# The last mixing product in single precision, without high and low parts

### What does this kernel compute?

```python
# x: (4, 96, 32, 32)
x = x + experts(x)                       # top 2 of 8 experts for each pixel
...
x1 = conv1(group-normalized x)           # 96 -> 24 channels
x_0, x_05, x_1 = 8 channels each
ifrft = abs(frft2d(Fre_out, -angle))     # 8 channels
x_1o  = irfft2(complex(mo * cos(po), mo * sin(po)))   # 8 channels
x_0o  = conv_0(x_0)                      # 8 channels
out   = x + conv2(concat([x_0o, ifrft, x_1o]))        # 24 -> 96 channels
```

### Which lines change?

The values and the matrix are no longer split. ScalarE's two copies of `mix`, VectorE's subtraction, the three loads and the two steps that made `c2b_parts` go, with their semaphores; one load of the matrix stays. The turns read `mix` itself, 16 channels wide with a stride of 32 elements, and the product contracts over 16 rows in plain single precision (`F32`). `mix_t` changes its type and moves, and the buffers behind it move up.

```diff
-        mix_parts = part(tail_parts, 0, [W, PARTS])
-        mix_f32 = part(tail_parts[:, :].bitcast(F32), 0, [W, PARTS])
-        c2b_parts = part(tail_parts, W * PARTS, [C], PARTS)
-        mix_t = part(tail_parts, W * PARTS + C, [W, P], PARTS)
+        mix_t = part(tail_parts[:, :].bitcast(F32), 0, [W, P], 2 * CH)
...
-                                   ("c2a", c2a_sb, conv2_t[0:CH, :])) + tuple(
-                                       ("c2b", c2b_sb[n * 2 * CH:(n + 1) * 2 * CH, :], conv2_t[CH:3 * CH, :]) for n in range(3)):
+                                   ("c2a", c2a_sb, conv2_t[0:CH, :]), ("c2b", c2b_sb, conv2_t[CH:3 * CH, :])):
...
-            act.wait_ge(ld["c2b"], 3 * 16)
-            act.activation(c2b_parts, c2b_sb, ACT.Copy).then_inc(c2b_high, 1)
...
-            act.wait_ge(mix_ready, 1)
-            high = mix_parts[:, :, 0:2 * CH].rearrange("p w c -> p c w")
-            act.activation(high, mix, ACT.Copy).then_inc(mix_high, 1)
-            act.activation(mix_parts[:, :, 4 * CH:PARTS].rearrange("p w c -> p c w"), mix, ACT.Copy).then_inc(mix_high, 1)
...
-                               ps[0:PARTS, 4 + g % 4, :], ACT.Copy).then_inc(mixt_copied, 1)
+                               ps[0:2 * CH, 4 + g % 4, :], ACT.Copy).then_inc(mixt_copied, 1)
...
             keep_warm(5, 4)
-            pe.wait_ge(mix_high, 2)
-            pe.wait_ge(mix_low, 1)
-            pe.wait_ge(c2b_high, 2)
+            pe.wait_ge(mix_ready, 1)
+            pe.wait_ge(ld["c2b"], 16)
...
-                    last = pe.transpose(ps[0:PARTS, 4 + g % 4, i * P:(i + 1) * P], mix_f32[:, g * GW + i, :], ident)
+                    last = pe.transpose(ps[0:2 * CH, 4 + g % 4, i * P:(i + 1) * P], mix[:, :, g * GW + i], ident)
...
-                mm(ps[0:C, g % 4, :], c2b_parts, mix_t[:, g * GW:(g + 1) * GW, :].rearrange("c w p -> c (w p)")).then_inc(fin_ready, 1)
+                mm(ps[0:C, g % 4, :], c2b_sb, mix_t[:, g * GW:(g + 1) * GW, :].rearrange("c w p -> c (w p)")).then_inc(fin_ready, 1)
...
-            dve.wait_ge(c2b_high, 1)
-            at = slice(2 * 2 * CH, PARTS)
-            dve.tensor_tensor(c2b_parts[at, :], c2b_sb[at, :], c2b_parts[at, :], ALU.subtract).then_inc(c2b_high, 1)
...
-            dve.wait_ge(mix_high, 1)
-            dve.tensor_tensor(mix_parts[:, :, 2 * CH:4 * CH], mix.rearrange("p c w -> p w c"), mix_parts[:, :, 0:2 * CH],
-                              ALU.subtract).then_inc(mix_low, 1)
```

More of the change, by code:

```diff
@@ L51 @@
 FCH = CH // C4
-PARTS = 3 * 2 * CH
 F32, F32R, BF16, I32, U32 = (mybir.dt.float32, mybir.dt.float32r, mybir.dt.bfloat16, mybir.dt.int32, mybir.dt.uint32)
@@ L186, in program @@
         tail_at = 2 * TOK - X_EARLY + TOP * W * C + 4 * NCH * P + 9 * NCH * P
-        tail_r = W * PARTS + C + TOK
+        tail_r = TOK
         tail, tail_parts, tail_rest = early(("tail", [128, tail_at], F32), ("tail_parts", [128, tail_r], F32R),
@@ L341, in program @@
         c2a_sb = more([C], CH)
-        c2b_sb = more([C], PARTS)
+        c2b_sb = more([C], 2 * CH)
         fold1 = more([C], CH)
@@ L385, in program @@
             sem("mag2_ready"), sem("mag_ready"), sem("ratio_ready"), sem("atan_ready"), sem("pha_ready"))
-        c2b_high, mix_high, mix_low = sem("c2b_high"), sem("mix_high"), sem("mix_low")
         lin_ready, lin_added = sem("lin_ready"), sem("lin_added")
```

### Where does the old version spend its time?

The page is one execution under the profiler, slowest core; times in us unless marked ns, Lnnn a source line. Parts: engine busy times, 40 slices in busy tenths (PEclk is TensorE's granted clock), DMA queues, the critical chain, the costliest instruction groups (busy, mean ns, idle before and its releaser), DMA issues.

```text
span 562.6 us, 10165 instructions
## 1 busy us (share of the span) xinstructions
PE 489.5 (87%) x2795; PEld 430.1 (76%) x2796; DVE 398.4 (71%) x619; ACT 200.5 (36%) x484; POOL 213.4 (38%) x242
## 2 busy tenths in 40 slices
PE   0777284689999999999999999999999996888786
PEld 0766284469889999999999999999999984575643
DVE  4898968966777777777777777777777741954854
ACT  0466355523333333333233333333333312434244
POOL 0413416222434444433444444443344217984000
PEclk9999887579999999999999999999999999789999
DMA  8500680268687876666676666666667436300003
GB/s 226 175 1 1 144 195 2 96 164 196 183 211 188 223 205 196 201 198 204 183 210 201 198 196 203 197 202 188 202 204 201 136 96 209 126 2 0 1 0 112
DMA packets 57680, 85.43 MB, mean 152 GB/s; under 512 B 8324, under 2 KB 48900, under 8 KB 57430
## 3 DMA queue, kind: packets, MB, share of 16 engines
q1 hardware_dynamic: 48964, 49.83, 32.5%
q0 software_dynamic: 7952, 35.23, 21.3%
q10 hardware_dynamic: 738, 0.05, 0.1%
HBM read 42.84 MB, written 10.13 MB: 94 GB/s over the span
## 4 chain that ended last, share of the span: by engine, by line
PE 71%; DVE 14%; DMA 8%; ACT 3%; issue 3%; SPq 1%; DVEq 0%
PE ps L862 65%; PE ps L986 4%; DMA hoods<-turn 4%; DMA k_early<-in_const 2%; DMA tail<-mixed 1%; DVE stats L1222 1%; DVE turn L1353 1%; SPq L481 1%; DVE whole_parts L1424 1%; PE ps L1189 1%; DMA mixed<-loop_sb,dst_idx 1%; DVE hood L1506 1%; DVE hood L1272 1%; DVE tail L1516 1%; PE ps L929 1%
## 5 line engine op out<-in xcount | busy, mean ns | idle before, releaser
L862 PE MATMUL ps<-wt_parts,hood_parts 128*128 x852 | 184.2, 352 | 1.5 <-ACT loop_sb L745 0.7
L862 PEld LDWEIGHTS ps<-wt_parts,hood_parts 128*128 128x128 f32 x852 | 142.6, 189 | 3.4 <-issue 2.9
L1458 DVE STREAM_TRANSPOSE ps<-hood 128x896 f32<-128x896 f32 x70 | 128.5, 1836 | 12.8 <-DMA hood<-hood 6.7
L579 POOL DMA_INDIRECT mixed<-loop_sb,dst_idx x71 | 69.9, 985 | 166.1 <-DVE loop_sb L1464 162.1
L745 ACT ACTIVATE loop_sb<-ps 128x384 f32<-128x384 f32 x71 | 34.8, 490 | 211.2 <-PE ps L862 211.2
L1468 DVE COPY loop_sb<-ps 128x384 f32<-128x384 f32 x71 | 39.5, 557 | 64.6 <-PE ps L986 64.5
L862 PEld LDWEIGHTS ps<-w_sb,loop_sb 128*128 128x128 f32 x426 | 58.6, 191 | 19.6 <-issue 1.0
L862 PE MATMUL ps<-wt_high,hood_parts 128*128 x284 | 72.3, 336 | 0.0
L574 POOL DMA_INDIRECT hood<-hoods,src_idx x48 | 46.8, 975 | 49.8 <-DMA hood<-hood 21.6
L862 PE MATMUL ps<-w_sb,loop_sb 128*128 x426 | 57.2, 270 | 0.7 <-DVE loop_sb L1468 0.7
L862 PE MATMUL ps<-wt_whole,loop_sb 128*128 x142 | 57.3, 484 | 0.0
(11 more groups left out here) (249 smaller groups left out, 648.6 us busy)
## 6 DMA issues: line engine op xcount, KB each, us to landing
hood<-hood SPq DMA_DIRECT2D x188, 112.0 KB
hood<-loop_sb SPq DMA_DIRECT2D x92, 112.0 KB
hoods<-turn SPq DMA_DIRECT2D x4, 1164.0 KB, 17.0
tail<-mixed SPq DMA_DIRECT2D x8, 384.0 KB, 6.2
arena<-in_x SPq DMA_DIRECT2D x4, 384.0 KB, 6.6
w_sb<-in_w SPq DMA_DIRECT2D x1, 1152.0 KB, 15.1
hood<-in_x SPq DMA_DIRECT2D x1, 1152.0 KB, 7.3
out<-hood SPq DMA_DIRECT2D x6, 192.0 KB, 2.2
```

The costliest lines, as they stand in the source:

```text
L579: pool.indirect_dma_start(mixed[:, :], bass.IndirectOffsetOnAxis(ap=dst_idx[:, t:t + 1], axis=0), res[:, t % RING, :], None).then_inc(scat ...
L862: return pe.matmul(o, lhsT, rhs, start=first, stop=last, **more)
L1458: dve.transpose(turned.rearrange("p (k i t) -> p t k i", k=KC, t=QUART), quarters_sb[s % TURN].rearrange("p (t j k) -> p t k j", t=QUART, ...
```

### What were the times without the change?

| what | us |
|---|---|
| median of three runs | 564.62 |
| profiled execution, its own time | 564.4 |
| its span | 562.6 |
| TensorE busy (share of the span) | 489.5 (87%) |
| VectorE, ScalarE, GpSimd busy | 398.4, 200.5, 213.4 |
| granted TensorE clock, 470 to 490 | 0.83 |
| granted TensorE clock, 548 to 551 and 551 to 560 | 1.00 |

### What happened to the run time?

Slower: a run takes 1.3% more time than it did.

The kernel became slower: 570.12 us (median of four runs, 569.31 to 572.57) against 563.25 us beside it, a ratio of 1.0134 with a 95% interval of 1.0095 to 1.0172. The profiled execution took 569.31 us, with a span of 567.5 us.

What follows compares the result with a forecast made beforehand. It took the chain of waits through TensorE to bound the kernel's end: first product near 552.1, rounds to 558.1, products to 561.6, add to 562.3, a sum of +2.7 us; predicted 567.2 us, range 563.5 to 570.5.

Steps and rivals of the forecast that it cites:

- the head: Last stage before the first turn: copies and subtraction go, but queued warm-up products let TensorE start only about 0.8 us earlier.
- +2.7 us: End of the kernel: the last add ends at 562.3 instead of 559.6, from a shorter head and a slower pace.
- the strongest way to a clearly slower time: Last 10 us: busier, longer products get TensorE's lower clock, nearly twice as long, about 576 us; slower by over 1% 0.20.
- The contraction over 16 rather than 48 rows saves nothing there.: Last-stage products: fewer contraction rows do not shorten a plain single-precision product, two records and 0.88 us.
- The 16 turns: Start of the last stage: they stay at 1.9 us, since 128 columns pass each time, whatever the width turned.
- A round: Last stage, four rounds of product and turns: 0.95 + 0.55 = 1.5 us each with a handover, to 558.1.
- A product: Last stage, 512 columns in plain single precision: two records of 0.44 us, 0.88 us; four after the rounds, to 561.6.

### Why was the prediction wrong?

**The main cause.** The change lengthened the last stage by 7.0 us (15.1 to 22.1 us, from the first warm-up record to the end), and the larger part of that is TensorE's clock: in both traces of the change it fell from 1.00 to 0.50, the higher to the lower of the engine's two levels (2.4 and 1.2 GHz), inside the fourth of four rounds of turns and products, and the last four products took about 1.7 us each instead of 0.86. It fell because the plain single-precision products contract over 16 rows: with the same products padded to 128 rows the clock stayed at 1.00 and the stretch was 16.4 us (about 1.1 us of that difference is a shorter handover between turns and products, last section). The sum by runs:

- the head: -0.9 us. With the split left out and a one-pass product on the 16 rounded rows, the stretch was 14.2 us (15.1 before).
- two records instead of one: +3.5 us. With the split kept and its 48 rows multiplied in plain single precision, the clock stayed at 1.00 and the stretch was 18.6 us.
- the clock: 22.1 - (18.6 - 0.9) = +4.4 us, the difference that is left. The trace of the change gives it too: the fourth round was 2.62 instead of 1.57 us, and from the start of the last four products to the last add it was 7.1 us instead of 3.6 in the run with 48 rows, together 4.5 us.

**The step that failed.** The prediction took +2.7 us as the likeliest case, with the clock at 1.00 to the end: its sum had no term for the clock, and it gave the lower clock only as the strongest way to a clearly slower time. That way is what the traces of the change show; the missing term is the 4.4 us, and the kernel lost 6.9 us (570.12 against 563.25). The sum without it, +2.7, is close to what the runs give without it: 3.5 - 0.9 = +2.6 us.

**The reason given for that way was wrong.** It said that the busier, longer products would bring the clock down. With the same plain products padded to 128 rows by zeros in the matrix and ones in the channels, TensorE was as busy and the clock stayed at 1.00, as it did with 48 rows. Nor was it the gaps between turns and products: with 48 rows a round took 1.58 us, with 16 rows 1.57. Wide products put between the 16-row ones put the fall off from the fourth product to the end of the seventh, and did not prevent it. So it is the two-record products on few rows, one after another, that went before the fall, not load. The size given, twice the last 10 us for about 576 us, was too large because the first three rounds still ran at the full clock.

**"The contraction over 16 rather than 48 rows saves nothing there."** Right for the length of a product (a round of 1.57 us against 1.58), and that was where the prediction stopped: it priced the rows by time and did not ask what they do to the clock. TensorE had no idle microsecond in the records before the fall, so "busy" in a profile did not mean that the clock was safe. The Trainium skill's page "TensorE: Matmul & The Clock Gate", in "HAM oscillation — how this bites in real kernels", puts the falls in its kernel down to waits for DMA in which TensorE idles. This trace shows a fall without such a wait: 2.00 of 2 us were busy at 1.00 ahead of it, and 1.00 of 1 us in the microsecond in which the clock fell.

**What held.** The head: forecast 0.8 us earlier, measured 0.9, since the queued warm-up records and not the copies then set the first turn. The 16 turns: 1.91 us as forecast. A round: forecast 1.5 us, measured 1.57 at full clock. A product: forecast 0.88 us, measured 0.86, by the spacing of the last adds in the padded run. The Trainium skill's page "FP8 and Floating Point Precision", section "TensorE Precision Notes", counts four passes for true single precision; 0.86 us for 512 columns at the higher level agrees, being 4.0 cycles a column.

**What stays open.** The two measurements of the change, 1.0134 and 1.0083, agree where their intervals overlap, 1.0095 to 1.0118, which is some 5.4 to 6.6 us; the trace's 7.0 us lies a little above. The clock's fall was seen in the two executions that have a trace; it may come later, or not at all, in some others. The runs with 128 and with 48 rows have one trace each; for their other executions only the times speak, which fit no fall. Why few rows bring the clock down, and what sets the moment, is not shown.

### What carries over to other kernels?

Price a change of precision on TensorE by the number of records and by the time of one: a 512-column product went from one record (0.25 us at most where four followed each other in the kernel before, their weight loads at 556.61 to 557.36) to two of 0.43 us, +3.5 us in this stage. Then ask how much of the array the longer product leaves unused: where long products on few rows follow each other, look at the granted clock of that stretch, whatever the busy share says. Filling the rows up with zeros in the matrix gave most of the loss back here: 16.4 us for the stage instead of 22.1. A split into parts that stacks 48 rows into one pass is not waste to be tidied away; here its preparation cost 0.9 us on the path and what replaced it cost 7.9.

### What was not expected of the hardware?

Besides the clock, the handover between turns and products depends on the rows. Timeline of the changed kernel, then of the run with the products padded to 128 rows (PE are products and turns, PEld weight loads; L850 and L856 are products, L1176 and L1182 turns):

```profile
549.79 1.09 PE L850 MATMUL ps<-tail_parts,tail_rest 16*96 16x512 f32 x2
550.82 0.32 PEld L1176 LDWEIGHTS ps<-k_sb,tail 128*16 128x16 f32 x4 [0.79 <-ACT tail_parts L843]
550.82 0.61 PE L1176 MATMUL ps<-k_sb,tail 128*16 128x128 f32 x4
```

```profile
553.56 1.02 PE L856 MATMUL ps<-tail_parts,tail_rest 128*96 128x512 f32 x2
553.99 0.09 PEld L1182 LDWEIGHTS ps<-k_sb,tail 128*16 128x16 f32 x1 [0.27 <-issue]
554.42 0.60 PE L1182 MATMUL ps<-k_sb,tail 128*16 128x128 f32 x4
```

Behind a product of 128 rows, the weights of the first turn load while the product still runs (553.99, with the first turn at 554.42). Behind one of 16 rows the load starts only with the turns (550.82). The round is 1.30 us with 128 rows, 1.57 with 16 and 1.58 with 48, at the same clock and the same record length: 0.27 us a round. Why the narrow product holds the load back was not tried.
